# A graph kernel whose edges with a clamped source are counted, whose expert work runs partly beside the gating, and whose edge step has another order on TensorE

**Profile.** The page is one execution under the profiler, slowest core; times in us unless marked ns, Lnnn a source line. Parts: engine busy times, 40 slices in busy tenths (PEclk is TensorE's granted clock), DMA queues, the critical chain, the costliest instruction groups (busy, mean ns, idle before and its releaser), DMA issues. The chain is left out here.

```text
span 2720.8 us, 54901 instructions
## 1 busy us (share of the span) xinstructions
PE 2145.4 (79%) x16992; PEld 1985.0 (73%) x16992; DVE 1532.3 (56%) x4563; ACT 1266.7 (47%) x2934; POOL 1823.2 (67%) x1849
## 2 busy tenths in 40 slices
PE   6578798898897999996566938888888888888810
PEld 5567788888786999995556838777777777777710
DVE  8867665555445666667112645555555555545486
ACT  6333344344436333333332526666666666666621
POOL 6177777666652777777774047777777777777737
PEclk9998899999998999997877969999999999999955
DMA  3233435445445666655333352222222222111157
GB/s 106 95 98 100 149 110 185 147 141 175 149 147 171 188 193 184 192 184 156 105 105 98 126 26 37 36 35 37 36 35 35 36 36 37 21 9 10 9 202 266
DMA packets 194397, 285.89 MB, mean 105 GB/s; under 512 B 76934, under 2 KB 148036, under 8 KB 193092
## 3 DMA queue, kind: packets, MB, share of 16 engines
q0 software_dynamic: 74928, 150.04, 21.2%
q1 hardware_dynamic: 79720, 121.58, 14.3%
q10 hardware_dynamic: 39596, 12.35, 1.9%
HBM read 209.57 MB, written 74.25 MB: 104 GB/s over the span
## 5 line engine op out<-in xcount | busy, mean ns | idle before, releaser
L1788 POOL DMA_INDIRECT nrow<-node_tab,eidx x792 | 749.8, 947 | 264.0 <-issue 241.1
L773 PE MATMUL ps_agg<-oh,msg 128*128 128x128 f32 x3840 | 556.2, 307 | 170.4 <-DMA msg<-table,src_i 162.6
L773 PEld LDWEIGHTS ps_agg<-oh,msg 128*128 128x128 f32 x3840 | 530.8, 220 | 203.3 <-issue 158.4
L881 POOL DMA_INDIRECT msg<-table,src_i x488 | 479.5, 983 | 192.0 <-issue 143.5
L1184 POOL DMA_INDIRECT msg<-table,src_i x472 | 460.4, 975 | 205.1 <-issue 138.9
L2071 PE MATMUL ps_ey<-big,ehid 128*128 128x256 f32 x1568 | 382.2, 387 | 133.5 <-DVE y_keep L1947 133.5
L2071 PEld LDWEIGHTS ps_ey<-big,ehid 128*128 128x128 f32 x1568 | 284.9, 192 | 181.0 <-issue 116.8
L2063 PE MATMUL ps_eh<-agg,big 128*128 (+1 forms) x3136 | 393.6, 279 | 2.0 <-ACT ehid L1836 2.0
L2063 PEld LDWEIGHTS ps_eh<-agg,big 128*128 128x128 f32 x3136 | 374.7, 192 | 16.4 <-ACT ehid L1836 2.4
L848 ACT ACTIVATE oh<-iota,nrel 128x128 f32<-128x128 f32 x488 | 156.0, 391 | 402.0 <-PE ps_agg L773 395.0
L1156 ACT ACTIVATE oh<-iota,nrel 128x128 f32<-128x128 f32 x472 | 150.6, 390 | 365.8 <-PE ps_agg L773 359.5
(11 more groups left out here) (266 smaller groups left out, 3081.4 us busy)
## 6 DMA issues: line engine op xcount, KB each, us to landing
a_tab<-big SPq DMA_DIRECT2D x9, 3136.0 KB
big<-a_tab SPq DMA_DIRECT2D x63, 448.0 KB, 3.6
yx_dram<-y_keep SPq DMA_DIRECT2D x144, 128.0 KB
msg<-table,src_i POOLq DMA_INDIRECT x960, 2.9
nrow<-node_tab,eidx POOLq DMA_INDIRECT x792
table<-x_sb SPq DMA_DIRECT2D x14, 896.0 KB, 4.1
agg<-yx_dram SPq DMA_DIRECT2D x6, 1920.0 KB, 8.6
yx_dram<-x_sb SPq DMA_DIRECT2D x7, 896.0 KB, 4.1
```

The lines of the kernel that those rows point to most:

```text
L773: last = t_.matmul(ps[:, h * WIN:(h + 1) * WIN], msg[:, t, h * P:(h + 1) * P], oh[:, t, :], start=(t == 0), stop=(t == GT - 1), skip_group ...
L881: nc.gpsimd.indirect_dma_start(msg[s][:, t, :], None, g["table1"], bass.IndirectOffsetOnAxis(ap=g["src_i"][:, at:at + 1], axis=0)).then_in ...
L1788: nc.gpsimd.indirect_dma_start(nrow[s][:, t, :], None, node_tab, bass.IndirectOffsetOnAxis(ap=idx[s][:, t:t + 1], axis=0)).then_inc(done, 16)
```

**Starting point.**

- time, median of 3 runs: 2730.28 us (2728.35 to 2731.78)
- the profiled execution: 2722.41 us, span 2720.8 us
- TensorE busy: 2145.4 us, 79%
- VectorE busy: 1532.3 us, 56%
- ScalarE busy: 1266.7 us, 47%
- GpSimd busy: 1823.2 us, 67%
- granted TensorE clock, mean: 0.918 of full speed
- first and last gather of the edge stage start at: 1593.5 us, 2583.4 us

**Reference program.**

```python
N = M = 6250; N_EDGES = 131072
x = x + gnn(src, dst, layernorm(x))           # two graph layers, 100,000 edges
y = layernorm(x)                              # 6250 rows of 256
h = (y @ W_gat).reshape(M, HEADS, NUM_EXPERTS)
src = concat(edge_index[0], arange(M))        # drawn from 0 to 8191, and one loop a row
dst = concat(edge_index[1], arange(M))
e = leaky_relu(a_src[src] + a_dst[dst], 0.2)
ee = exp(e - segment_max(e, dst)[dst])
alpha = ee / (segment_sum(ee, dst)[dst] + 1e-16)
agg = segment_sum(h[src] * alpha, dst) + b_gat
scores = layernorm(agg).reshape(M, HEADS, NUM_EXPERTS).mean(1)
w = softmax(top_k(scores, 2))
for ei in range(4):
    hh = gelu(y @ W1[ei] + b1[ei])            # 256 -> 512
    out = out + g[ei] * (hh @ W2[ei] + b2[ei])  # 512 -> 256
x = x + out
```

**Modification.** Sources are clamped to row 6249 as before, but an edge with that source gets a sort key 8192 above its destination. It sorts behind the others and is not gathered: a histogram over the 224 sorted columns from 576 to 799 counts such edges for each destination, and the gating adds count times one weighted row. 76 edge steps are left. They carry 38 expert tiles; the other 11 run in `route`, where gating, combining and expert outputs share VectorE in an order fixed when the program is built. 28 tiles go through memory, 13 stay in `y_keep`, and 8 are added straight to the rows. In each edge step TensorE does transposes and destination products ahead of the expert passes, and ScalarE copies the transposes ahead of the GELUs. Loads of `route` hold two tiles instead of three, in three slots instead of four.

```diff
-STEPS = 2 * NT + 1
+STEPS = 76
 FI = STEPS // SETS
-TAIL = STEPS - FI * SETS
 FM = STEPS * ST
-
-KEEP = NT - NT // 4 * 3
-NOUT = NT - KEEP
+H0, H1 = 576, 800
+NHE = (H1 - H0) // HC
+assert FI * SETS == STEPS and NHE * HC == H1 - H0
+
+EP = 2
+FA = STEPS * EP // NE
+NOUT, KEEP = 28, 13
+NDIR = NT - NOUT - KEEP
 BITS = 13
+SAME = 1 << BITS
...
-        def words(step):
-
-            v = nc.vector
-            step(v.tensor_scalar(esrc_i, esrc_i, float(N - 1), None, ALU.min))
-            step(v.tensor_scalar(edst_i, edst_i, float((1 << BITS) - 1), None, ALU.min))
-            step(v.tensor_scalar(edst_i, edst_i, BITS, WORD, ALU.logical_shift_left, ALU.bitwise_or))
-            step(v.tensor_tensor(g["key"][0].bitcast(I32), edst_i, esrc_i, ALU.bitwise_or))
...
+            def words(step):
+
+                src, dst, same = ed["src_i"], ed["rel"].bitcast(I32), g["key"][1].bitcast(I32)
+                step(v.tensor_scalar(src, src, float(N - 1), None, ALU.min))
+                step(v.tensor_scalar(same, src, float(N - 1), None, ALU.is_ge))
+                yield
+                step(v.scalar_tensor_tensor(same, dst, float(N), same, ALU.is_ge, ALU.max))
+                step(v.tensor_scalar(dst, dst, float(SAME - 1), None, ALU.min))
+                yield
+                step(v.scalar_tensor_tensor(dst, same, float(SAME), dst, ALU.mult, ALU.add))
+                step(v.tensor_scalar(dst, dst, BITS, WORD, ALU.logical_shift_left, ALU.bitwise_or))
+                yield
+                step(v.tensor_tensor(g["key"][0].bitcast(I32), dst, src, ALU.bitwise_or))
+                yield
+
...
-                step(v.tensor_scalar(by_tile(spare_i), word, BITS, (1 << BITS) - 1, ALU.arith_shift_right, ALU.bitwise_and))
+                step(v.tensor_scalar(by_tile(spare_i), word, BITS, 2 * SAME - 1, ALU.arith_shift_right, ALU.bitwise_and))
                 step(v.tensor_copy(ed["left"][:, :], spare_i))
+                counted, high = spare_i[:, H0:H1], ed["rel"].bitcast(I32)[:, 0:H1 - H0]
+                step(v.tensor_scalar(high, counted, 7, None, ALU.arith_shift_right))
+                step(v.tensor_scalar(g["dst_hi"][:, 0:H1 - H0], high, float(SAME // P), None, ALU.subtract))
+                step(v.tensor_scalar(counted, counted, P - 1, None, ALU.bitwise_and))
+                step(v.tensor_copy(g["dst_lo"][:, 0:H1 - H0], counted))
+                step(v.tensor_copy(iota_t[:, :, :], iota[:, :].unsqueeze(2).to_broadcast([P, P, HC])))
+                dve.sem_inc(hused, 2)
...
+                for lo, hi in ((0, H0), (H1, FT)):
+                    step(v.tensor_scalar(spare[:, lo:hi], ed["left"][:, lo:hi], float(SAME), -float(SAME), ALU.is_ge, ALU.mult))
+                    step(v.tensor_tensor(ed["left"][:, lo:hi], ed["left"][:, lo:hi], spare[:, lo:hi], ALU.add))
...
+            def count_onehots(n):
+                s = n % 2
+                dve.wait_ge(hused, n + 1)
+                for o, key, size in ((oh_lo[s], g["dst_lo"], P), (oh_hi[s], g["dst_hi"], NT)):
+                    last = v.tensor_tensor(o[:, :, :], iota_t[:, 0:size, :],
+                                           key[:, n * HC:(n + 1) * HC].unsqueeze(1).to_broadcast([P, size, HC]), ALU.is_equal)
+                last.then_inc(hoh, 1)
...
+                n = k - COUNT
+                if 0 <= n < NHE:
+                    pe.wait_ge(hoh, n + 1)
+                    for t in range(HC):
+                        last = t_.matmul(ps_cnt[:, 0:NT], oh_lo[n % 2][:, :, t], oh_hi[n % 2][:, :, t],
+                                         start=(n == 0 and t == 0), stop=(n == NHE - 1 and t == HC - 1),
+                                         skip_group_check=True)
+                    last.then_inc(hused, 1)
...
-                        if not last or s < TAIL - 1:
-                            for p in range(EP):
-                                gelu(j * EP + p, (s * EP + p) % NE)
-                        if not last or s + 2 < TAIL:
+                        if not last or s + 2 < SETS:
                             turned(j + 2, (s + 2) % SETS)
-                        if not last or s + 1 < TAIL:
+                        for p in range(EP):
+                            gelu(j * EP + p, (s * EP + p) % NE)
+                        if not last or s + 1 < SETS:
...
                 def body(i, first=False, last=False):
-                    for s in range(TAIL if last else SETS):
+                    for s in range(SETS):
                         j = i * SETS + s
+                        if not last or s + 2 < SETS:
+                            step_turn(j + 2, (s + 2) % SETS)
+                        if not last or s + 1 < SETS:
+                            step_destinations(i if s + 1 < SETS else i + 1, j + 1, (s + 1) % SETS)
                         for p in range(EP):
-                            if not last or s < TAIL - 1:
-                                up(i * (SETS * EP // NE) + s * EP // NE, j * EP + p, (s * EP + p) % NE)
-                            if (not first or s > 0) and (not last or s - 1 < TAIL - 1):
+                            up(i * (SETS * EP // NE) + s * EP // NE, j * EP + p, (s * EP + p) % NE)
+                            if not first or s > 0:
                                 down((j - 1) * EP + p, ((s - 1) * EP + p) % NE)
-                        if not last or s + 2 < TAIL:
-                            step_turn(j + 2, (s + 2) % SETS)
-                        if not last or s + 1 < TAIL:
-                            step_destinations(i if s + 1 < SETS else i + 1, j + 1, (s + 1) % SETS)
                         step_sums(j, s)
...
+        def output():
+
+            n = done[0]
+            tile, e = FA + n // NE, n % NE
+            done[0] += 1
+            dve.wait_ge(r_ymm, n + 1)
+            if n < UK:
+                v.tensor_tensor(y_keep[:, tile - NOUT, e * D:(e + 1) * D], ps_y[n % 2][:, 0:D], b2[:, e, :],
+                                ALU.add).then_inc(r_y, 1)
+                return
+            if n > UK:
+                dve.wait_ge(r_dir, n - UK)
+            v.tensor_tensor(part[n % 2][:, :], ps_y[n % 2][:, 0:D], b2[:, e, :], ALU.add).then_inc(r_y, 1)
+            dve.wait_ge(r_y, n + 1)
+            x = x_late(tile - NOUT)
+            v.scalar_tensor_tensor(x, part[n % 2][:, :], gate[:, tile, e:e + 1], x, ALU.mult, ALU.add).then_inc(r_dir, 1)
...
+        def combine():
+            for q in range(Q):
+                dve.wait_ge(r_in[q % F], (q // F + 1) * 16)
+                for e in range(NE):
+                    for a in range(TG):
+                        if e > 0:
+                            dve.wait_ge(r_add, q * (NE * TG) + (e - 1) * TG + a + 1)
+                        x = yx[q % F][:, a, NE * D:NX]
+                        v.scalar_tensor_tensor(x, yx[q % F][:, a, e * D:(e + 1) * D], gate[:, q * TG + a, e:e + 1], x,
+                                               ALU.mult, ALU.add).then_inc(r_add, 1)
+                        yield 0.55
+
+        spent = -8.0
+        for cost in gates():
+            spent += cost
+            if spent >= 3.4 and done[0] < UK:
+                output()
+                spent = 0.0
+        dve.wait_ge(r_xk, 48)
+        for cost in combine():
+            spent += cost
+            if spent >= 2.9 and done[0] < U:
+                output()
+                spent = 0.0
+        while done[0] < U:
+            output()
...
+        def load(q):
+            sp.dma_start(yx[q % F], yx_dram[q * TG:(q + 1) * TG, :, :].rearrange("a p d -> p a d")).then_inc(r_in[q % F], 16)
+        for q in range(F):
+            load(q)
+        for i, x in enumerate(x_at):
+            lo, hi = NOUT + i * CUT, min(NOUT + (i + 1) * CUT, NT)
+            sp.dma_start(x, yx_dram[lo:hi, :, NE * D:NX].rearrange("a p d -> p a d")).then_inc(r_xk, 16)
+        for q in range(Q):
+            sp.wait_ge(r_add, (q + 1) * (NE * TG))
+            sp.dma_start(out[q * (TG * P):(q + 1) * (TG * P), :].rearrange("(a p) d -> p a d", p=P),
+                         yx[q % F][:, :, NE * D:NX]).then_inc(r_out[q % F], 16)
+            if q >= 1 and q - 1 + F < Q:
+                sp.wait_ge(r_out[(q - 1) % F], ((q - 1) // F + 1) * 16)
+                load(q - 1 + F)
...
+        def up(n):
+            tile, e = FA + n // NE, n % NE
+            if n >= 2:
+                pe.wait_ge(r_hh, n - 1)
+            for f in range(FC):
+                for h in range(DC):
+                    last = mm(ps_h[n % 2][:, f * P:(f + 1) * P], w1[:, h, e, f * P:(f + 1) * P],
+                              xt[:, h, tile * P:(tile + 1) * P], start=(h == 0), stop=(h == DC - 1), skip_group_check=True)
+            last.then_inc(r_h, 1)
+
+        def down(n):
+            pe.wait_ge(r_hh, n + 1)
+            if n >= 2:
+                pe.wait_ge(r_y, n - 1)
+            for f in range(FC):
+                last = mm(ps_y[n % 2][:, 0:D], hid[n % 2][:, f, :], w2[:, n % NE, f, :], start=(f == 0),
```

(193 more changed lines are left out.)

245 lines of the change are left out of this document (135 added, 110 removed).

**Outcome.** The edit saved 5.7% of the run time.

The changed kernel took 2575.38 us (median of 4 runs, 2573.08 to 2579.31), and the kernel before, run beside it, 2731.03 us (2728.35 to 2731.93). The ratio is 0.9433, with a 95% interval of 0.9417 to 0.9449: 155.7 us faster. The two profiled executions, 2720.8 and 2577.3 us long, lie 143.5 us apart; the one of after is the slowest of its four runs.

| stretch | before, us | after, us | difference |
|---|---|---|---|
| start to the first gather of layer 2 | 863.2 | 864.5 | +1.3 |
| to the last gather of layer 2 | 603.0 | 612.3 | +9.3 |
| to the first gather of the edge stage | 127.3 | 131.5 | +4.2 |
| to the last gather of the edge stage | 989.9 | 759.7 | -230.2 |
| to the end | 137.4 | 209.3 | +71.9 |

What follows compares the result with a forecast made beforehand. GpSimd's gathers were taken to bound the edge stage at 10.0 us a step, with TensorE a close second. The terms -230 - 1 + 80 = -151 us gave 2579 us, range 2545 to 2630 us.

Steps and rivals of the forecast that it cites:

- The main step: Edge stage: GpSimd's gathers set the pace at 10.0 us a step, so 23 steps fewer take 230 us off.
- The gathers set the pace of the edge stage, and 23 steps less save 230 us: Edge stage: 99 steps took 990 us at GpSimd's pace; 76 are left, and 23 at 10.0 us are 230 us.
- the near second limit: Edge stage: TensorE, busy for 8.6 us of each 10.0 us step, was called a close second to GpSimd.
- The new order of the edge step changes nothing: Edge stage: loop through the moved destination product about 9.5 us, under 10.0, so the step stays at GpSimd's pace.
- The feared case: Edge stage: the moved destination product's loop limits at 12.5 us a step, ending at 2769 us; slower had chance 0.03.
- The counting costs 3 us: Layer 2: the histogram falls where TensorE is 59% and VectorE 16% busy, and was put at 3 us.
- 4 us come back because the building of the sort keys leaves the transform: Transform: the key building leaves it, which was to give 4 us back.
- Nothing else was expected ahead of the edge stage: Ahead of the edge stage: only 3 us for counting and 4 us back for key building, entered as -1 us.
- The gating stage gives back 80 us: After the edge stage: about 197 us against 121 us before, plus 4 us for the last down products, 80 us back.
- 13 us were set aside for waits and low clock: Gating stage: 5 us of low clock after the stage change and 8 us of stalls around the loads.

**Why the prediction was right.**

The time was put at 2579 us with a range of 2545 to 2630 us, and came to 2575.38 us. The main step was right. By the profiles the stretches ahead of the edge stage took 15 to 16 us more than forecast and the work moved beside the gating 8 us less; that the two partly cancel is luck.

- **The gathers set the pace of the edge stage, and 23 steps less save 230 us: right.** This is the main cause of the result. The stage took 759.7 us in place of 989.9 us, 230.2 us less, with 608 gathers in place of 792, each starting 1.25 us after the last. With more than half of the expert products left out of the edge stage it still took 759.2 us; with four of every eight gathers left out, and everything else kept, a step fell from 10.0 to 8.43 us. TensorE was the near second limit that the forecast called it: it was then busy for 98% of the time.
- **The new order of the edge step changes nothing: right.** With the old order put back the stage took 758.9 us and the kernel 2572.84 us. The order moves TensorE's wait from the down product to the destination product. The loop through that product had been put at 9.5 us a step by adding up busy times; with half of the gathers gone the step took 8.43 us in the new order and 8.42 us in the old, so that estimate was too high, on the safe side. The feared case, this loop at 12.5 us a step, did not come; no row had been given for the 12.5 us.
- **The counting costs 3 us: about right in size, not in its reason.** The reason given was that TensorE and VectorE are mostly idle where it falls. But GpSimd's gathers pace layer 2, and what holds them up counts, however idle the others are. In one stretch of the counting the mean gather took 989 ns, against 952 ns before and 959 ns with the one-hots cut to a fraction. Over the whole counting that is an estimate of 2.4 to 4.2 us.
- **4 us come back because the building of the sort keys leaves the transform: this step failed.** The first layer-2 gather started at 864.5 us in place of 863.2 us. Before, the four operations (3.3 us of VectorE) ran beside the last loads of weights and bias, and the next layer's loads started 4.0 us after the last of those was issued, with the key building and without it. SyncE's issues (start us, us), first of the kernel before, then of the changed one:

```profile
857.35 1.17 SPq L1067 DMA_DIRECT2D big<-in_b  x1
862.53 2.79 SPq L1136 DMA_DIRECT2D big<-a_tab  x6
```

```profile
858.71 1.17 SPq L1062 DMA_DIRECT2D big<-in_b  x1
863.88 2.76 SPq L1137 DMA_DIRECT2D big<-a_tab  x6
```

- **Nothing else was expected ahead of the edge stage: missed.** In the profiles the edge stage began 14.8 us later than before. 9.3 us are longer gathers in layer 2, of which the counting explains 2.4 to 4.2 us; 4.2 us lie behind the layer and 1.3 us ahead of it. The rest stays open. The changed kernel and five variants of it that count in full, one profiled execution each, took 608.7 to 612.3 us for the layer and 128.4 to 132.1 us from there to the edge stage, against 603.0 and 127.3 us in the one profile of the kernel before, but that one was also 9 us quicker than its kernel's median. How much of the excess is the kernel and how much that execution is not shown.
- **The gating stage gives back 80 us: 71.9 us measured, with two terms off that partly cancel.** A pass was sized by adding the busy times of its two groups, 3.96 us; from one pass's start to the next one's it is 3.51 us, since the spans of successive products overlap, so 44 passes need 154.4 us and not 174 us. Against that, 13 us were set aside for waits and low clock, and both took 24.3 us. The waits alone took 20.0 us: 13.1 us for VectorE's outputs, which stand in a fixed order between combining operations that wait for loads or run beside GpSimd's additions (with these additions left out they fell to 6.7 us), and 6.9 us for ScalarE, which stood waiting for the gates while a GELU was due. Behind the two longest waits TensorE also ran at 1.2 GHz for a few us, which cost some 4.3 us. Only the wait for loads had been named beforehand (a load was put at 6.5 us and took 7.4 us); ScalarE's had not.

The sum by the profiles is 1.3 + 9.3 + 4.2 - 230.2 + 71.9 = -143.5 us, where -151 us was forecast; the medians give -155.7 us. The 12 us between -143.5 and -155.7 us are the spread of single executions: the one profiled before was 9 us under its median of 2731.03 us, and the one after 4 us over its own. In which stretch those 12 us lie no profile shows, so the terms of a few us are known no better than that.

**What to carry to other kernels.**

Find the engine whose instructions follow one another at a fixed distance in a stage, here GpSimd with 1.25 us a gather for a whole millisecond, and price a change of that stage by its count, down to the next limit (here TensorE at 8.43 us a step); reordering the others moved a wait here and saved nothing. Size dense work on TensorE by the distance of two starts, not by adding busy spans. Work put "into the idle time" of one engine is free only if it leaves the pacing engine alone: the counting made the pacing gathers longer. And work whose order on an engine is fixed at build time made TensorE wait here wherever that order met a load or another engine's answer.
